# One plan of 71 expert blocks in place of two plans of 40, and attention's weighing in pairs of key tiles

**Trace summary.** The page is one execution under the profiler, slowest core; times in us unless marked ns, Lnnn a source line. Parts: engine busy times, 40 slices in busy tenths (PEclk is TensorE's granted clock), DMA queues, the critical chain, the costliest instruction groups (busy, mean ns, idle before and its releaser), DMA issues. The chain is left out here.

```text
span 3057.6 us, 57346 instructions
## 1 busy us (share of the span) xinstructions
PE 2803.3 (92%) x19442; PEld 1773.1 (58%) x19443; DVE 1824.0 (60%) x3512; ACT 1479.7 (48%) x2480; POOL 827.3 (27%) x1064
## 2 busy tenths in 40 slices
PE   5999998997699969999999999999999999965997
PEld 3555555555588835555555555555555555545886
DVE  6777777775666745555655545555555455555666
ACT  1555555555344434454444445455454445433443
POOL 3142422312573311111111111112111111126632
PEclk8999999998699979999999999999999999977998
DMA  5400000001334249999889998899988899862222
GB/s 109 85 15 15 8 15 15 15 15 42 90 112 131 80 109 203 205 206 205 202 197 205 205 205 192 200 204 202 206 199 197 200 206 205 200 210 59 64 73 83
DMA packets 206705, 411.82 MB, mean 135 GB/s; under 512 B 46049, under 2 KB 114538, under 8 KB 201066
## 3 DMA queue, kind: packets, MB, share of 16 engines
q1 hardware_dynamic: 197354, 391.03, 55.6%
q0 software_dynamic: 9216, 19.02, 1.8%
HBM read 39.43 MB, written 42.24 MB: 27 GB/s over the span
## 5 line engine op out<-in xcount | busy, mean ns | idle before, releaser
L2271 DVE STREAM_TRANSPOSE m_turned<-m_sig 128x1024 f32<-128x1024 f32 x512 | 613.4, 1227 | 540.1 <-ACT m_sig L2127 434.3
L2127 ACT ACTIVATE m_sig<-m_f_ps 128x1024 f32<-128x1024 f32 x512 | 496.5, 1022 | 316.4 <-PE m_f_ps L1993 316.4
L2006 PE MATMUL m_v_ps<-m_sig,m_tok 128*64 128x512 f32 x2048 | 497.8, 607 | 0.0
L2018 PE MATMUL m_v_ps<-m_sigT,m_tok 128*64 128x256 f32 x4096 | 466.2, 380 | 14.9 <-DMA m_sigT<-m_turned 14.7
L918 DVE TENSOR_REDUCE a_maxima<-a_bank 128x1 f32<-128x512 f32 (+4 forms) x624 | 364.0, 642 | 129.1 <-PE a_bank L535 83.5
L691 ACT ACTIVATE a_prob<-a_bank 128x512 f32<-128x512 f32 (+1 forms) x608 | 324.4, 586 | 231.3 <-PE a_bank L547 227.7
L1993 PE MATMUL m_f_ps<-m_swap,m_own 64*128 64x512 f32 x1536 | 419.3, 406 | 12.9 <-DMA m_swap<-m_own 10.7
L2018 PEld LDWEIGHTS m_v_ps<-m_sigT,m_tok 128*64 128x64 f32 x4096 | 294.1, 137 | 222.2 <-issue 56.9
L1993 PE MATMUL m_f_ps<-m_own,m_swap 64*128 64x512 f32 x1536 | 419.2, 405 | 0.0
L2175 POOL TENSOR_TENSOR m_own<-m_uv,m_own 128x1024 fp32r<-128x1024 f32 x64 | 151.9, 2374 | 744.0 <-ACT m_own L2112 744.0
L1993 PEld LDWEIGHTS m_f_ps<-m_swap,m_own 64*128 64x128 f32 x1536 | 270.8, 186 | 113.3 <-issue 48.3
(11 more groups left out here) (326 smaller groups left out, 4406.5 us busy)
## 6 DMA issues: line engine op xcount, KB each, us to landing
m_sigT<-m_turned SPq DMA_DIRECT2D x2048, 128.0 KB, 2.5
m_swap<-m_own SPq DMA_DIRECT2D x64, 512.0 KB, 4.4
m_swap<-m_own SPq DMA_DIRECT2D x64, 256.0 KB, 5.1
f_t_rows<-f_sent_rows SPq DMA_DIRECT2D x162, 65.0 KB, 1.9
f_sent_rows<-clear_rows SPq DMA_DIRECT2D x40, 260.0 KB, 7.5
k_apart<-a_kT SPq DMA_DIRECT2D x64, 128.0 KB, 2.4
f_h<-back_rows SPq DMA_DIRECT2D x8, 512.0 KB, 5.5
back_rows<-f_y_rows,f_goes_to POOLq DMA_INDIRECT x160, 2.3
```

What stands on the lines that cost most here:

```text
L2006: mm = pe.matmul(v2_ps[h * RANK:(h + 1) * RANK, :], tok[p][:, 0, j + s * SIDE, :], sig[j % 2][s][:, h * HALF:(h + 1) * HALF], start=(j == ...
L2018: mm = pe.matmul(v1_ps[h * RANK:(h + 1) * RANK, g * 2 * P:(g + 1) * 2 * P], tok[p][:, 1, jj, :], sigT[g][:, :, 2 * h:2 * h + 2, jj, :].rea ...
L2127: act.activation(sig[j % 2][s][:, :], f_ps[s][:, :], ACT.Sigmoid).then_inc(sig_ready, 1)
L2271: dve.transpose(turned[g][:, :, q, :, :], sig[j % 2][s][:, :].rearrange("p (t j a) -> p j t a", j=4, a=STACK)).then_inc(turn_ready, 1)
```

**Starting point.**

| | us |
|---|---|
| median of 3 executions | 3063.1 (3060.3 to 3065.0) |
| profiled execution, its own time | 3059.3 |
| its span | 3057.6 |
| TensorE busy | 2803.3 (92%) |
| VectorE busy | 1824.0 (60%) |
| ScalarE busy | 1479.7 (48%) |
| GpSimd busy | 827.3 (27%) |
| TensorE busy, 60 to 650 us (attention) | 545.0 of 590 |
| TensorE busy, 835 to 1090 us (blocks of f1) | 237.5 of 255 |
| TensorE busy, 2790 to 3057.6 us (blocks of f2 and end) | 232.9 of 267.6 |

**Task.**

```python
x = x + attention(layernorm(x))          # per-head layernorm of q and k, causal softmax
x = x + ffn(layernorm(x))
x = x + message(layernorm(x))            # sigmoid(u v^T) per channel, used in both directions
x = x + ffn(layernorm(x))

def ffn(x):
    h = x + layer_norm(x, ln1_g, ln1_b) @ attn_w.T
    t = layer_norm(h, ln2_g, ln2_b)                       # 4096 tokens
    top_vals, top_idx = top_k(t @ gate_w.T, 2)            # 2 of 8 experts
    rw = softmax(top_vals)
    out = sum over the two chosen e of
          rw_e * ((silu(t @ gate_proj[e].T) * (t @ up_proj[e].T)) @ down_proj[e].T)
    return h + out
```

**Patch.** The plan of the blocks covers both halves at once. The first half fills whole blocks of its experts and opens one more for each expert's rest; the second half first fills those open blocks, and then whole and open ones of its own. So a plan has three zones of eight experts, 71 blocks in all, of which the first 39 hold all rows of the first half and the first 25 no row of the second. There is one table of the blocks' experts, made after the second half's count. All loops over blocks are written out (no turn of eight). The second half's sends go 14 ahead of the first scatter, the adding of the first sums starts at block 18, and the first half's results are added beside blocks 46 to 69, in steps of two tiles in three blocks. In attention the key tiles 4 and 5, and 6 and 7, are weighed in one go (six times in a group in place of eight); tile 4's weights are put into the unused half of its buffer, so that tile 6's don't overwrite them.

The diff, cut to its core:

```diff
-HALF_NB = -(-(TOP * ALL // HALVES + EXPERTS - 1) // UNROLL) * UNROLL
-NB = HALVES * HALF_NB
+FULL_NB = TOP * ALL // HALVES - (EXPERTS - 1)
+HALF_NB = TOP * ALL // HALVES + EXPERTS - 1
+NB = TOP * ALL + EXPERTS - 1
...
+        WEIGHED_AFTER = {LAST_OF[1]: (0,), LAST_OF[2]: (1,), LAST_OF[3]: (2,), LAST_OF[4]: (3,), LAST_OF[6]: (4, 5)}
+        WEIGHED_LATE = (6, 7)
+        MOVED = {4: HALF}
+        def prob_cols(j, q0, q1):
+            off = MOVED.get(j, 0)
+            return slice(q0 - off, q1 - off)
...
-                if i > LAST_OF[0] and i in LAST_OF:
-                    yield "weigh", LAST_OF.index(i) - 1
+                for n in WEIGHED_AFTER.get(i, ()):
+                    yield "weigh", n
...
-    LEAD = 6
-    HALF_STEPS = HALF_NB // UNROLL
+    LEAD = 14
+    SUMS_FROM, BACK_AFTER, ADDS_FROM, ADDS_PAIR = 18, HALF_NB + 12, HALF_NB + 7, 3
+    ZONES = 3
...
+            for n in range(UNROLL, NB):                      # SyncE: the loads
+                if n == FULL_NB:
+                    sp.wait_ge(sent[1], 16 * SENT)
...
+                sp.wait_ge(goes_ready, n - UNROLL + 1)
+                load(n)
...
+                if n == BACK_AFTER:
+                    bring_back(0)
...
-            turn_rows((0, 0))
-            body(0, True)
-            with pe.Fori(1, NB // UNROLL) as it:
-                body(it, False)
+            for b in range(NB):                              # TensorE
+                p, e = b % 2, experts[b]
+                if b >= 2:
+                    turn_inner(b - 2)
+                if b >= 3:
+                    down(b - 3, experts.pop(b - 3))
+                if b + 1 < NB:
+                    pe.wait_ge(t32_ready, b + 1)
+                    turn_rows(b + 1)
+                pe.wait_ge(t_lo_ready, b + 1)
...
+                products(gate[p], 0, e, p).then_inc(gate_full, 1)
...
+                products(up[p], 1, e, p).then_inc(up_full, 1)
+                if b + 1 < NB:
+                    experts[b + 1] = expert(b + 1)
...
-            for n in range(HALF_NB):
+            for n in range(NB):                              # GpSimd
                 scatter(n)
                 if LEAD + n < SENT:
                     send(1, LEAD + n)
...
+                bounds = [P, NB, ZONES * EXPERTS]            # VectorE, once, after the second half's count
+                numbers = tally[a][:, 2 * FLAT:2 * FLAT + NB].unsqueeze(2).broadcast_to(bounds)
+                starts = firsts[:, :, :].rearrange("p n e -> p (n e)").unsqueeze(1).broadcast_to(bounds)
+                link(dve.tensor_tensor(at_block[:, :, :], numbers, starts, ALU.is_ge))
+                link(dve.tensor_reduce(expert_sum[:, :], at_block[:, :, :], AX.X, ALU.add))
+                for _ in range(ZONES - 1):
+                    link(dve.tensor_scalar(zone[:, :], expert_sum[:, :], float(EXPERTS), -float(EXPERTS), ALU.is_gt, ALU.mult))
+                    link(dve.tensor_tensor(expert_sum[:, :], expert_sum[:, :], zone[:, :], ALU.add))
...
+            def add_beside(n):
+                pair, place_in = divmod(n, ADDS_PAIR)
+                t = 2 * pair
+                if place_in == 0:
+                    if t % GTOK == 0:
+                        dve.wait_ge(landed[t // GTOK], 16)
+                    add_choice(0, t, t, 0)
+                    add_choice(0, t + 1, t + 1, 0)
+                else:
+                    add_choice(0, t + place_in - 1, t + place_in - 1, 1)
+                    if first_time and t + place_in >= 2:
+                        token_stats(t + place_in - 2)
```

More of the change, by code:

```diff
@@ L37, with scattered_by @@
 HALVES = 2
-HALF_NB = -(-(TOP * ALL // HALVES + EXPERTS - 1) // UNROLL) * UNROLL
-NB = HALVES * HALF_NB
-AHEAD = 6
+FULL_NB = TOP * ALL // HALVES - (EXPERTS - 1)
+HALF_NB = TOP * ALL // HALVES + EXPERTS - 1
+NB = TOP * ALL + EXPERTS - 1
 RING = 4
 ROW = DIM + 2
-DUMP = TOP * (ALL // HALVES) * P
+DUMP = TOP * ALL * P
+CLEARED = range(0, NB, RING)
+def scattered_by(blocks, i):
+    return 16 * len(range(i, blocks, RING))
 def ds(start, size):
@@ L365, in sequence @@
                     if prev and step == 2:
-                        yield "weigh", TILES - 1
+                        for n in WEIGHED_LATE:
+                            yield "weigh", n
                     if prev and step == 4:
@@ L460, in clear_sent @@
             def clear_sent(name):
-                for rows in k["sent_rows", name]:
-                    for n in range(0, HALF_NB, RING):
-                        sp.dma_start(rows[n * P:(n + RING) * P, :].rearrange("(n p) e -> p n e", p=P), k["clear_rows"][:, :, :]).then_inc(rows_clear, 16)
+                for n in CLEARED:
+                    m = min(RING, NB - n)
+                    sp.dma_start(k["sent_rows", name][n * P:(n + m) * P, :].rearrange("(n p) e -> p n e", p=P),
+                                 k["clear_rows"][:, 0:m, :]).then_inc(rows_clear, 16)
             def spread(u, g):
@@ L644, in _ @@
                 shifted = group(u, b, g, True, False, g < GROUPS - 1, shifted)
-            weigh(u, b, GROUPS - 1, TILES - 1, u.n)
+            for n in WEIGHED_LATE:
+                weigh(u, b, GROUPS - 1, n, u.n)
             normed = [turn_out(u, GROUPS * BATCH - 1, n) for n in range(HALVES_OF)]
@@ L1075, in moe_phase @@
         blocks_int = sb("blocks_int", [P, EXPERTS], U32)
-        blocks, first0, first1 = (sb(n, [P, EXPERTS]) for n in ("blocks", "first0", "first1"))
-        at_block = sb("at_block", [P, HALF_NB, EXPERTS])
-        expert_sum, code_of = sb("expert_sum", [P, NB]), sb("code_of", [P, NB + 1])
+        parts, reach0, reach1 = (sb(n, [P, 2, EXPERTS]) for n in ("parts", "reach0", "reach1"))
+        rest, open_rows, jump = (sb(n, [P, EXPERTS]) for n in ("rest", "open_rows", "jump"))
+        firsts = sb("firsts", [P, ZONES, EXPERTS])
+        half_blocks = sb("half_blocks", [P, 1])
+        beyond, places_of = sb("beyond", [P, HALF_TILES, EXPERTS]), sb("places_of", [P, TOP, HALF_TILES, EXPERTS])
+        at_block = sb("at_block", [P, NB, ZONES * EXPERTS])
+        expert_sum, zone, code_of = sb("expert_sum", [P, NB]), sb("zone", [P, NB]), sb("code_of", [P, NB])
         expert_of = sb("expert_of", [1, NB], I32)
@@ L1199, in _, with load @@
                 ins.then_inc(raw_in[c % RAWS], 16)
-            def load(n, a, slot):
-                sp.dma_start(t_rows[slot][:, :], sent_rows[a][ds((n - a * HALF_NB) * P, P), :]).then_inc(loaded[slot], 16)
+            def load(n):
+                sp.dma_start(t_rows[n % UNROLL][:, :], sent_rows[n * P:(n + 1) * P, :]).then_inc(loaded[n % UNROLL], 16)
             def keep_weights(piece):
@@ L1209, in keep_weights, with kept_by @@
                 sp.dma_start(k["weights"][i][:, cols].bitcast(F32), prepared[i][:, cols].bitcast(F32)).then_inc(weights_kept, 16)
[L1211 to L1228, removed]
+            def kept_by(n):
+                return KEPT * len(prepared) * (n - UNROLL) // (NB - UNROLL)
             def bring_back(a):
                 sp.wait_ge(x_summed, GROUPS_ALL)
-                for s in scattered:
-                    sp.wait_ge(s, 16 * (a + 1) * (HALF_NB // RING))
-                rows = back_rows[a][0:TOP * HALF_TILES * P, :].rearrange("(t p n) e -> p t n e", p=P, n=TOP)
+                for i, s in enumerate(scattered):
+                    sp.wait_ge(s, scattered_by((HALF_NB, NB)[a], i))
+                rows = back_rows[0:DUMP, :].rearrange("(t p n) e -> p t n e", p=P, n=TOP)
                 for g in range(HALF_GROUPS):
+                    at = a * HALF_TILES + g * GTOK
                     sp.dma_start(landing[a][:, g * TOP * COLS:(g + 1) * TOP * COLS].rearrange("p (t n e) -> p t n e", n=TOP, e=DIM),
-                                 rows[:, g * GTOK:(g + 1) * GTOK, :, :]).then_inc(landed[a * HALF_GROUPS + g], 16)
+                                 rows[:, at:at + GTOK, :, :]).then_inc(landed[a * HALF_GROUPS + g], 16)
             sp.wait_ge(sent[0], 16 * SENT)
             for n in range(UNROLL):
-                load(n, 0, n)
-            steps = NB // UNROLL
-            crossing = HALF_STEPS - 1
+                load(n)
             if first_time:
@@ L1247, in _ @@
                 sp.wait_ge(down_taken, DOWNS)
[L1248 to L1264, removed]
+            for n in range(UNROLL, NB):
+                if n == FULL_NB:
+                    sp.wait_ge(sent[1], 16 * SENT)
+                    if first_time:
+                        sp.wait_ge(weight_full, CHUNKS)
+                        for rows, src in ((slice(0, RANK), "u"), (slice(RANK, P), "v")):
+                            sp.dma_start(factors[rows], d[src].rearrange("(c r) z -> r c z", r=RANK)).then_inc(factors_in, 16)
+                sp.wait_ge(goes_ready, n - UNROLL + 1)
+                load(n)
+                if first_time:
+                    for piece in range(kept_by(n), kept_by(n + 1)):
+                        keep_weights(piece)
+                if n == BACK_AFTER:
+                    bring_back(0)
```

(204 more changed lines are left out.)

94 lines of the change are left out of this document (30 added, 64 removed).

**Effect.** Change in run time: -2.6%.

The kernel after takes 2987.14 us (median of 4, 2985.75 to 2988.9), and the kernel before, run beside it, 3064.06 us (3060.34 to 3070.35): 77 us less. The ratio is 0.9744, with a 95% interval of 0.9728 to 0.9761. The profiled execution took 2985.75 us and spans 2984.0 us, 73.6 us less than the profile before.

A forecast was written before the change was run, and what follows sets the result against it. The prediction took TensorE to bound the kernel where the change acts, at about 2.8 us a block. It summed 3063 - 51 (blocks) - 6 (loops) - 6 (attention) + 8 (starts) = 3008 us and predicted 3007, range 2990 to 3024.

The forecast's parts named there:

- The direction: Whole kernel: faster by over 0.2% at chance 0.95, within 0.2% at 0.02, slower at 0.03.
- the largest term: Expert stages: nine of 80 blocks removed in each of two stages, 18 x 2.83 = 51 us, all on the path.
- the two smaller gains: Written-out loops in the expert stages and paired weighing in attention, counted at 6 us each.
- the step that failed by its reading: Expert stages: nine loop ends dropped in each, at most 18 x 0.47 = 8.5 us, counted as 6.
- the other term that was sized too small: Attention's weighing: 32 fewer changes of TensorE's work shape at 0.29 us each, some 7 us, 6 in the sum.
- the discount: Attention: a little of the gain lost where the second of a pair waits; some 7 us, 6 in the sum.
- The longer start: Starts of both expert stages: larger table, zone steps and longer route of both halves add some 8 us in all.
- The way to slower: Expert blocks: fetching written-out instructions stalls each by 0.5 us and more, 71 us, giving about 3080 us; chance of slower 0.03.

**Why the prediction was wrong: the blocks were sized rightly, the smaller gains too small.**

The forecast was 3007 us, from 2990 to 3024; measured were 2987.1 us. The direction and the largest term held, and the sum missed by 20 us, because the two smaller gains came out larger: the loops by 9 us and attention by 8, against 5 us for a cost that was left out; some 6 us more are unexplained.

- **The main cause of the outcome is the 18 blocks that are gone.** The prediction said that TensorE sets the pace at 2.83 us a block whether the rows are real or not, so nine blocks less in each of two stages save 51 us. With nine cleared blocks put back in each stage, the kernel after took 3045.2 us and its stages got 25.5 and 25.7 us longer: 51.2 us. This step held.
- **The loops: the step that failed by its reading.** The prediction took one long block, 3.30 us from 2901.09 to 2904.39, for the end of a turn of the loop, put the most that the loops could give at 8.5 us, and counted 6. That block was long because VectorE's subtraction waited for a sum on GpSimd (2.01 us and not 0.29); what the loop cost stood elsewhere in each turn, in one to three longer steps; just ahead of the step that was read it was one of 3.15 us, with a wait of TensorE's weight load marked "issue" (0.53 us). With the loops alone written out the results of the two stages came in 9.6 and 5.6 us sooner, 15.2 us in all, and the kernel took 3045.1 us beside 3059.4.
- **A cost that was left out.** The change puts its eight sums two blocks apart, and each lengthens one block to 3.3 us. With 80 blocks and written-out loops in both, the two stages took 225.1 us each from first to last result in the changed order, and 222.8 and 222.4 in the old one: 5.0 us back in all. So loops and sums together gave 10 us where 6 were counted.
- **Attention: the other term that was sized too small.** The prediction priced 32 fewer changes between weighing and scores by the idle issue before the weighing, 0.29 us each. That is 9.3 us, but it wrote some 7 and put 6 into the sum. The idle time that it named even rose, from 32.7 to 40.4 us. The busy time of TensorE, freed of the clock's part, fell by 8 to 10 us, 0.26 to 0.30 us a change; so the price was near, by luck, and the discount was not. The Trainium skill says on the page TensorEngine Tiling (Array Packing), under Key Properties, that changing the tiling mode drains the engine. The fall of the busy time fits that, though no row shows a drain itself. The prediction missed a second effect: weighing tile 6 a group later fills time in which TensorE waited for the spread keys (17.4 us before, 8.7 with tiles 6 and 7 alone weighed together), though a new wait for ScalarE (6.6 us) takes most of that back. Idle time in the stage fell by only 2.7 us, from 49.1 to 46.4. Net of the clock the stage is 12.2 us shorter after, and 14.0 us with it. With attention's part alone the kernel took 3042.2 us beside 3061.4, which is 13 to 25 us; the span times the mean granted clock, over all executions, fell by 10.0 us, give or take 2.6.
- **The longer start held.** The prediction counted 8 us for the longer routes and the one large table; the times from a stage's start to its first result grew by 5.9 and 2.0 us, 7.9 in all. The first of these is the less certain, as the older code took 103.7 to 108.7 us there in five profiles. At the rate that the prediction named, the table's comparison would have taken 2.6 us and not the 2 it wrote; it took 1.92.
- **The way to slower did not come.** Stalls from fetching written-out instructions would have made every block longer by 0.5 us; blocks away from the sums take 2.82 to 2.85 us after, those beside the heavier additions near the end too.

By the traces: -51.2 for the blocks, -15.2 for the loops, +5.0 for the sums, -14.0 for attention, +7.9 for the starts, and -6.1 us that no experiment explains (2.1 before the first weighing, which came at 87.0 us again with nine blocks put back in each stage; 0.6 between f1 and the message stage; 3.4 in the message stage, where the older code took 1622.5 to 1626.9 us in five profiles and the new order 1621.4 and 1621.5). That is the -73.6 us of the spans. Open is also attention's gain in time: tiles 6 and 7 alone gained 10 us and tiles 4 and 5 alone at most 5, less together than the 19 us with both. Some 9 of these 19 came with a higher mean granted clock, 0.9575 against 0.9549. Whether the change raises the clock is not shown, and the kernel after, with 0.9547, did not have it. The range was too narrow for a sum of five terms with such a part in it.

**What to carry to other kernels.**

Where one engine paces a row of like blocks, the number of blocks times the steady step gives the gain, and nine cleared blocks put back showed it within half a microsecond. Price a loop from several of its turns, against the length that all steps would have at the steady pace (232.4 us for 79 steps of 2.83 us leaves 9 us), and not from one long step, before which something else may have waited. Work moved into a known wait of the pacing engine can save time, but look for the wait that follows it: here most of it came back as a wait for another engine. And take off what the clock cost before two executions are compared: here two pairs of tiles that gained 10 and 3 us in time could not be told apart without it.

**What the runs showed of the hardware.**

- A sum on GpSimd (1.27 us, both inputs in SBUF) held up a VectorE subtraction that also has two inputs there: 2.01 us, and not 0.29. The Trainium skill, on the page SBUF — State Buffer in the section SBUF: two separate sides, describes a port pair that the two engines share and that one of them holds for a whole instruction. The trace agrees in that the subtraction ended 0.16 us after the sum did (2831.79 and 2831.63). Who took the pair first it doesn't show: the subtraction's record starts 0.58 us before the sum's (2829.78 and 2830.36).
- A turn of an eight-block loop cost some 1.1 us in f1 and 0.6 us in f2 (9.6 and 5.6 us over nine turns each, the passage between VectorE's two loops among them), and nothing could be seen of a cost of 80 blocks written out, which take 2.82 to 2.84 us each away from the sums.
- TensorE's granted clock fell to its lower level for some microseconds in attention, at places that are in part the same in all seven profiles (some 35 us and 200 to 210 us after the first weighing) and in part not. In the profile before, one such fall follows a wait of 2.3 us that ended at 524.56. The stretches around it (us, TensorE busy and instructions, the other engines, granted clock, DMA share, GB/s):

```profile
522.00:524.00 2.00, 0.25 (x2) 0.00 (x0) 1.99 (x2) 0.91 (x2) 1.92 (x2) 1.00 0.00 0
524.00:526.00 2.00, 1.44 (x3) 0.83 (x4) 1.93 (x6) 0.00 (x0) 2.00 (x1) 0.88 0.00 0
526.00:528.00 2.00, 2.00 (x11) 1.70 (x11) 1.63 (x4) 0.60 (x1) 1.92 (x2) 0.50 0.03 8
528.00:530.00 2.00, 2.00 (x15) 0.70 (x17) 1.63 (x3) 0.60 (x1) 0.74 (x1) 0.77 0.00 0
```

  In 526 to 528 us the grant is 0.50, the lower level of 1.2 GHz, with TensorE busy throughout. A like wait of 2.04 us, which ended at 516.40, was not followed by one.
